# A mixture of experts: tokens sorted by expert into blocks of 128 slots, in place of every expert on every token

**Profile.** The page is one execution under the profiler, slowest core; times in us unless marked ns, Lnnn a source line. Parts: engine busy times, 40 slices in busy tenths (PEclk is TensorE's granted clock), DMA queues, the critical chain, the costliest instruction groups (busy, mean ns, idle before and its releaser), DMA issues.

```text
span 1879.7 us, 22968 instructions
## 1 busy us (share of the span) xinstructions
PE 1756.8 (93%) x7600; PEld 1426.2 (76%) x7600; DVE 972.7 (52%) x1508; ACT 453.7 (24%) x778; POOL 537.4 (29%) x323
## 2 busy tenths in 40 slices
PE   0455999999999999999999999999999999999998
PEld 0344778888888888888888888888888888888886
DVE  6888544444444444444444444444444444444444
ACT  4566312112121211212112121211212112121211
POOL 4555222323223222222323223222222323223221
PEclk9777999999999999999999999999999999999999
DMA  3011221111111111111111111111111111111112
GB/s 131 23 32 31 50 86 50 62 50 50 62 50 67 45 65 51 46 67 49 62 50 49 62 50 66 46 63 53 46 67 49 63 50 49 62 50 66 45 51 98
DMA packets 42144, 106.46 MB, mean 57 GB/s; under 512 B 2992, under 2 KB 3120, under 8 KB 42128
## 3 DMA queue, kind: packets, MB, share of 16 engines
q1 hardware_dynamic: 42128, 106.27, 16.4%
HBM read 100.43 MB, written 5.83 MB: 57 GB/s over the span
## 4 chain that ended last, share of the span: by engine, by line
PE 89%; DVE 6%; issue 2%; ACT 1%; POOL 1%; DMA 0%; DVEq 0%; ACTq 0%; POOLq 0%; SPq 0%
PE bank L793 30%; PE bank L795 30%; PE bank L794 29%; DVE ctx_s_sb L625 0%; DVE xs_sb L639 0%; ACT ctx_v_sb L369 0%; ACT xb_sb L375 0%; DVE rs_sb L572 0%; DVE xT_lo_sb L654 0%; DVE xa_sb L646 0%; DVE stat_sb L559 0%; DVE xs_sb L533 0%; DMA ctx_v_sb<-ctxT 0%; POOL rs_sb L288 0%; DVE biased_sb L752 0%
## 5 line engine op out<-in xcount | busy, mean ns | idle before, releaser
L587 DVE TENSOR_TENSOR y_sb<-bank,y_sb 128x512 f32<-128x512 f32 x800 | 550.9, 689 | 394.9 <-PE bank L795 394.9
L793 PE MATMUL bank<-xT_hi_sb,w_hi_sb 128*128 128x512 f32 x1600 | 631.9, 395 | 0.0
L795 PE MATMUL bank<-xT_hi_sb,w_lo_sb 128*128 128x512 f32 x1600 | 627.7, 392 | 0.0
L794 PE MATMUL bank<-xT_lo_sb,w_hi_sb 128*128 128x512 f32 x1600 | 624.9, 391 | 0.0
L318 POOL TENSOR_TENSOR silu_h_sb<-silu_h_sb,c_bc_sb 128x512 f32<-128x512 f32 x200 | 260.1, 1301 | 1228.5 <-ACT silu_h_sb L384 1213.8
L596 DVE SCALAR_TENSOR_TENSOR silu_h_sb<-bank,bias_h_sb,silu_h_sb 128x512 f32<-128x512 f32 x200 | 150.2, 751 | 421.8 <-PE bank L795 412.7
L795 PEld LDWEIGHTS bank<-xT_hi_sb,w_lo_sb 128*128 128x128 f32 x1600 | 301.2, 188 | 70.7
L794 PEld LDWEIGHTS bank<-xT_lo_sb,w_hi_sb 128*128 128x128 f32 x1600 | 300.9, 188 | 67.8
L793 PEld LDWEIGHTS bank<-xT_hi_sb,w_hi_sb 128*128 128x128 f32 x1600 | 300.7, 188 | 63.8
L793 PE MATMUL bank<-w_hi_sb,h_hi_sb 128*128 128x512 f32 x800 | 318.1, 398 | 5.0 <-DVE h_lo_sb L602 4.9
L358 ACT ACTIVATE h_hi_sb<-silu_h_sb 128x512 fp32r<-128x512 f32 x200 | 126.6, 633 | 792.2 <-DVE silu_h_sb L596 792.2
(11 more groups left out here) (90 smaller groups left out, 588.3 us busy)
## 6 DMA issues: line engine op xcount, KB each, us to landing
c_bc_sb<-cexp SPq DMA_DIRECT2D x200, 256.0 KB
w_raw_sb<-w_all SPq DMA_DIRECT2D x50, 769.0 KB, 4.3
ctx_v_sb<-ctxT SPq DMA_DIRECT2D x4, 1024.0 KB, 5.3
y_sb<-x SPq DMA_DIRECT2D x4, 1024.0 KB, 6.1
out<-y_sb SPq DMA_DIRECT2D x3, 1024.0 KB, 4.3
cexp<-cwT_sb SPq DMA_DIRECT2D x4, 352.0 KB
out<-y_sb SPq DMA_DIRECT2D x4, 256.0 KB, 3.5
cexp<-cwT_sb SPq DMA_DIRECT2D x4, 48.0 KB
```

What stands on the lines that cost most here:

```text
L587: V.tensor_tensor(y[:, q, :], psY[i % 2][:], y[:, q, :], ALU.add).then_inc(S["y_free"], 1)
L793: nc.tensor.matmul(out, a_hi, b_hi, start=start, stop=False)
L794: nc.tensor.matmul(out, a_hi, b_lo, start=False, stop=False)
L795: return nc.tensor.matmul(out, a_lo, b_hi, start=False, stop=stop)
```

**Timings so far.**

- time, median of 3 runs: 1880.44 us (1879.6 to 1880.56)
- span of the profiled execution: 1879.7 us
- TensorE busy: 1756.8 us, 93%
- weight loads busy: 1426.2 us, 76%
- VectorE busy: 972.7 us, 52%
- GpSimd busy: 537.4 us, 29%
- ScalarE busy: 453.7 us, 24%
- chain that ended last: TensorE 89%, VectorE 6%, issue 2%
- DMA: 106.46 MB, mean 57 GB/s

**Computes.**

```python
x = x + jnp.tanh(g_xattn[0]) * _L0_xattn_ref(_layernorm(x), ctx_2048)   # fp8-like grid, einsum 'emk,enk->emn'
xf = _layernorm(x).reshape(-1, 512)
probs = jax.nn.softmax(xf @ gate_w.T, axis=-1)
_, idx = jax.lax.top_k(probs + gate_b, 6)
cw = ...                                  # probs at idx, scattered to 16 columns, else 0
for each expert e:                        # W1, W3: 352 x 512, W2: 512 x 352
    h = silu(xf @ W1.T + B1) * (xf @ W3.T + B3)
    y = y + cw[:, e:e+1] * (h @ W2.T + B2)
z = silu(xf @ ws1.T + bs1) * (xf @ ws3.T + bs3) @ ws2.T + bs2           # hidden size 704
x = x + jnp.tanh(g_ffn[0]) * (y + z)
```

**Patch.** The dense steps now hold the shared expert alone: 6 chunks, 24 steps. Its last chunk also carries the routing weights as 17 extra rows, against which stand the biases of the down projections. After routing, the kernel counts each expert's tokens, gives each of a token's six choices a slot in a buffer of 111 x 128 rows in DRAM (each expert begins on a block boundary), and GpSimd scatters the normalised rows there by indirect DMA, with the slot numbers and weights behind each row. The buffer is filled with zeros at the start by ScalarE's queue. Then 111 blocks run. A block's expert is read from a table into registers, and the tokens are now the stationary operand and the weights the moving one. GpSimd loads and splits the weights of each expert into one of two places. The result of each block goes back to the buffer, scaled by its weight; GpSimd gathers each token's six rows and adds them to `y`, one choice at a time.

```diff
-HID = E * H + HS
-CH = -(-HID // P)
-STEPS = CH * NB
+CHS = -(-(HS + E + 1) // P)
+STEPS = CHS * NB
+NBLK = T * TOP_K // P + E - 1
+XW = D + PW
+PIECES = ((W1, 704), (W1 + 704, 704), (W3, 704), (W3 + 704, 704), (W2, 768), (W2 + 768, 768))
...
+            def prepare(e):
+                s = e % 2
+                if e == 1:
+                    pool.wait_ge(S["y_ready"], NT * STEPS)
+                if e > 1:
+                    last = pool.value_load(ends[0:1, e - 2:e - 1], min_val=1, max_val=NBLK + 1)
+                    pool.wait_ge(S["yb"], last)
+                    pool.sem_inc(S["passed"], 1)
...
+                for q, (at, size) in enumerate(PIECES):
...
+                    pool.wait_ge(raw_in[n % RAWS], 16 * (n // RAWS + 1))
+                    pool.tensor_copy(hi, src).then_inc(S["e_hi"], 1)
...
+                    pool.tensor_tensor(lo, src, hi.bitcast(F32), ALU.subtract).then_inc(S["e_done"], 1)
+                    if n + RAWS < E * len(PIECES):
+                        pool.wait_ge(S["e_done"], n + 1)
+                        load_piece(n + RAWS)
+
+            def send(i):
+                j = i % 2
+                pool.wait_ge(xn_in[j], 16 * (i // 2 + 1))
+                pool.wait_ge(S["meta_done"], i // NT + 1)
+                pool.tensor_copy(xrow[j][:, D:XW], meta[:, i, :]).then_inc(S["meta_put"], 1)
+                pool.wait_ge(S["meta_put"], i + 1)
+                for c in range(TOP_K):
+                    pool.indirect_dma_start(xs_d, bass.IndirectOffsetOnAxis(ap=pos[:, i, c:c + 1], axis=0),
+                                            xrow[j][:], None, bounds_check=NBLK * P - 1, oob_is_err=False
+                                            ).then_inc(sent[j], 16)
...
+            for g in range(2, CHS):
+                for i in range(4 * (g - 2), 4 * (g - 1)):
+                    send(i)
+                split_lo(g)
+
+            def combine(c):
...
+                pool.wait_ge(S["y_st"], whole)
...
+                def add(i):
+                    n = c * TILES + i
+                    pool.wait_ge(got[n % GB], 16 * (n // GB + 1))
+                    pool.tensor_tensor(y[:, i, :], y[:, i, :], gb[n % GB][:, 0:D], ALU.add).then_inc(S["added"], 1)
+
+                for i in range(TILES + GB - 1):
+                    if i < TILES:
...
+                        pool.indirect_dma_start(gb[n % GB][:], None, xs_d,
+                                                bass.IndirectOffsetOnAxis(ap=pos[:, i, col:col + 1], axis=0),
+                                                bounds_check=NBLK * P - 1, oob_is_err=False).then_inc(got[n % GB], 16)
+                    if i >= GB - 1:
+                        add(i - GB + 1)
+
+            for e in range(E):
+                prepare(e)
+                if e >= E - TOP_K + 2:
+                    if e == E - TOP_K + 2:
+                        pool.wait_ge(S["y_free"], 2 + NT * STEPS)
+                    combine(e - (E - TOP_K + 2))
+            combine(TOP_K - 2)
+            combine(TOP_K - 1)
...
+            xs_t = xs_d.rearrange("(n p) w -> p n w", p=P)
+            for a in range(0, NBLK, 28):
+                n = min(28, NBLK - a)
+                act.dma_start(xs_t[:, a:a + n, :], t["zero"].unsqueeze(1).broadcast_to([P, n, XW])
+                              ).then_inc(S["cleared"], 16)
...
+            def place(b):
+                ready = pe.value_load(table[0:1, bass.ds(b * 2, 1)], min_val=len(PIECES),
+                                      max_val=len(PIECES) * E)
+                off = slot(b * 2 + 1)
+                pe.wait_ge(S["e_done"], ready)
+                return off
...
+            def up_b(b, o, off, which):
...
+                for c in range(KC):
+                    hi, lo = weights(off, 0, at + c * H, H), weights(off, 1, at + c * H, H)
+                    last = three(out, xb_hi[j][:, c, :], xb_lo[j][:, c, :], hi, lo, c == 0, c == KC - 1)
...
+            def down_b(b, o, off):
...
+                for c in range(KH):
+                    hi, lo = weights(off, 0, W2 + c * D, D), weights(off, 1, W2 + c * D, D)
+                    last = three(psY[j][:], hT_hi[j][:, c, :], hT_lo[j][:, c, :], hi, lo, c == 0, c == KH - 1)
...
+            with pe.Fori(0, LOOPS) as k:
+                for o in (1, 2):
+                    before = slot(k * 4 + (o * 2 - 1))
+                    off = place(k * 2 + o)
+                    up_b(k * 2 + o, o, off, 0)
+                    tokens_T(k * 2 + (o + 1), o + 1, k + (o + 1) // 2)
+                    up_b(k * 2 + o, o, off, 1)
+                    down_b(k * 2 + (o - 1), o - 1, before)
+                    hidden_T(k * 2 + o, o)
```

More of the change, by code:

```diff
@@ new lines, in build @@
+        ident = cst[:, C_IDENT:C_IDENT + P]
+        slot_no = cst[:, C_SLOT:C_SLOT + NBLK + 1]
+        with ExitStack() as old:
+            w_raw = sb("w_raw", [P, W], stack=old)
+            w_hi0 = sb("w_hi0", [P, 3 * D], F32R, old)
+            w_lo0 = sb("w_lo0", [P, 3 * D], F32R, old)
+            with ExitStack() as older:
+                ctx_m = sb("ctx_m", [P, KC * D], stack=older)[:]
+            w_hi1 = sb("w_hi1", [P, 3 * D], F32R, old)
+            w_lo1 = sb("w_lo1", [P, 3 * D], F32R, old)
+            sh = sb("silu_h32", [P, 4, BT], stack=old)
+            h_hi = [sb(f"h_hi{j}", [P, BT], F32R, old) for j in range(2)]
+            h_lo = [sb(f"h_lo{j}", [P, BT], F32R, old) for j in range(2)]
@@ new lines, in build @@
+        hT_lo = [sb(f"hT_lo{j}", [P, KH, P], F32R) for j in range(2)]
+        yo = [sb(f"yo{j}", [P, D]) for j in range(2)]
+        gb = [sb(f"gb{j}", [P, XW]) for j in range(GB)]
+        sb("spare", [P, 2195])
+        with ExitStack() as old:
+            ctx_v = sb("ctx_v", [P, KC * D], stack=old)
+            ctx_hi = sb("ctx_hi", [P, KC, D], F32R, old)
+            ctx_lo = sb("ctx_lo", [P, KC, D], F32R, old)
+            xa = sb("xa", [P, NT, D], stack=old)
+            xb = sb("xb", [P, NT, D], stack=old)
+            gate_raw = sb("gate_raw", [P, KC, E], stack=old)
+            gate_hi = sb("gate_hi", [P, KC, P], F32R, old)
+            gate_lo = sb("gate_lo", [P, KC, P], F32R, old)
+            tri_r = sb("tri_r", [P, P], F32R, old)
+            ones_r = sb("ones_r", [P, P], F32R, old)
+            score = sb("score", [E, BT], stack=old)
+            gt = sb("gt", [P, 3, NT, E], stack=old)
+            biased = sb("biased", [P, 2, NT, E + 2], stack=old)
+            cw = sb("cw", [P, NT, P], stack=old)
+            cwT_hi = sb("cwT_hi", [P, BT], F32R, old)
+            cwT_lo = sb("cwT_lo", [P, BT], F32R, old)
+            xT_hi = sb("xT_hi", [P, KC, T], F32R, old)
+            xT_lo = sb("xT_lo", [P, KC, T], F32R, old)
@@ new lines, in build @@
+        xrow = [sb(f"xrow{j}", [P, XW]) for j in range(2)]
+        with ExitStack() as old:
+            p_mat = sb("p_mat", [P, TILES, E], stack=old)
+            eq = sb("eq", [P, NT, TOP_K, E], stack=old)
+        raw = [sb(f"raw{j}", [P, RAW]) for j in range(RAWS)]
+        b13 = sb("b13", [P, 2 * 2 * H])
+        wts = sb("wts", [P, 2 * 2 * WEXP], F32R)
+        a_hi, a_lo = h_hi, h_lo
+        xm = sh
+        xn_d = nc.dram_tensor("xn_d", [T, D], F32).ap()
+        xs_d = nc.dram_tensor("xs_d", [NBLK * P, XW], F32).ap()
@@ L149, in val @@
-        def val(k, o, per=1, extra=0):
-            return k * (BODY * per) + (o * per + extra)
+        brow = [sem(f"brow{j}") for j in range(2)]
+        xn_in = [sem(f"xn_in{j}") for j in range(2)]
+        sent = [sem(f"sent{j}") for j in range(2)]
+        raw_in = [sem(f"raw_in{j}") for j in range(RAWS)]
+        xrow_in = [sem(f"xrow_in{j}") for j in range(2)]
+        got = [sem(f"got{j}") for j in range(GB)]
+        SEED, SEEDED = 1, ("tp1", "tp2", "xmm", "gtp", "cwt_free", "psT_free", "psX_free", "yb")
@@ new lines, in build, with half, prep, wait_apart @@
+        LAG, LAGGED = 2, ("x_tp", "c_done", "ta_done", "tb_done", "yo_done")
+        block = ctx.enter_context(nc.Block())
+        def half(v, h):
+            n = KC * D // 2
+            return v[:, h * n:(h + 1) * n]
+        def prep(e, name, b, n, per):
+            e.wait_ge(S[name], b * per + n + (SEED if name in SEEDED else 0))
+        def wait_apart(e, name, value):
+            e.wait_ge(S["set_up"], SETUP)
+            e.wait_ge(S[name], value)
+        def rounds(round_):
+            for r in range(NB + 1):
+                round_(r, r < NB, r > 0, r < NB - 1)
@@ L247, in wait_apart @@
[L247 to L263, removed]
-            round_(0, True, False, True)
-            with e.Fori(1, NB - 1) as r:
-                round_(r, True, True, True)
-            round_(NB - 1, True, True, False)
-            round_(NB, False, True, False)
+                sp.dma_start(ctx_dst, ctx_t[b]).then_inc(S["ctx_in"], 16)
@@ new lines, in _, with load_tile @@
+            load_ctx(1)
+            for b in range(NB):
+                store_xn(b)
+                if b + 2 < NB:
+                    load_ctx(b + 2)
```

(201 more changed lines are left out.)

654 lines of the change are left out of this document (404 added, 250 removed).

**After the run.** The edit saved 4.9% of the run time.

The changed kernel takes 1788.39 us, median of four runs (1781.44 to 1791.54), against 1880.5 us before: a ratio of 0.951, 95% interval 0.949 to 0.953. It is faster by 92 us, where 480 us had been forecast.

The account below looks back on a forecast made before the run. TensorE was taken to bound the kernel from about 180 us on. Blocks starting at 430, plus 890 for blocks, 50 for stalls and 40 for the tail, gave 1410 us; predicted 1400 us, range 1220 to 1570.

Parts of the forecast that it names:

- The direction and its ground: Whole kernel: faster at chance 0.95, since TensorE bounds it and the change removes most of its 7200 matmuls.
- A block at 8 us: Each of 111 blocks: 7.0 us of matmuls and transposes plus 1 us for register reads and waits, 890 us in all.
- A prologue of 195 us: Before the shared expert: 180 us as before, with a 30 MB clear beside the loads and ranking added, 195 us.
- blocks from 430 us: Start of the blocks: near 430 us instead of 385, because scatters and the first expert's split lie partly on the path.
- The zero fill of 30 MB: In the prologue: clearing the slot buffer runs beside the loads; with ranking it moves 180 us to 195.
- 235 were allowed: Between prologue at 195 us and blocks near 430: shared expert's steps, scatters and the first expert's split.
- The scatters: During the shared steps: GpSimd issues 96 indirect scatters, allowed 1.5 us though no row prices one.
- Stalls of 50 us for weights: Between experts: short experts finish about as fast as GpSimd splits the next, and gathers stand between splits; 50 us.
- of the kind that was named: Among the blocks: from the thirteenth expert on, gathers stand between splits, part of the 50 us of stalls.
- A tail of 40 us: After the last block: the last of six gather passes, 16 adds at over 1.3 us each with gathers, 40 us.
- A lower clock in the blocks: TensorE's granted clock in the blocks: no term in the sum; a drop to 0.65 only in the slower case.
- The way to the slower side that was named: In every block: stalls drop the clock to 0.65, a block takes 13 us; with slow scatters 1950 us; slower 0.04.

Follow-up runs that it names:

- constant placement: Changed kernel with TensorE's block loop written out and table reads, waits and weight addresses made constants for this input; 1555.2 us, ratio to before 0.827.

**Why the forecast was wrong.**

The forecast was 1400 us (1220 to 1570); measured were 1788. The direction and its ground held: the time was bound by TensorE's 7200 dense matmuls, and putting 864 shared ones and 111 blocks of sorted tokens in their place took 580 us off its busy time. But 485 us of new TensorE idle time (123 to 608 us) took most of it back. That is the main cause of the small gain. Three things that stand in front of TensorE's work make most of the 388 us by which the forecast was missed: register reads and a loop before each block, the zero fill of the slot buffer on ScalarE's queue at the start, and the splitting of each expert's weights into high and low parts on GpSimd. With the loop and the register reads taken out of TensorE's program alone the kernel took 1555 us (233 less), with the zero fill moved to SyncE's queue alone 1727 us (61 less), with the weight splits begun earlier alone 1715 us (74 less), and with all three 1417 us. Of these 371 us 300 are idle time of TensorE, and 71 are busy time: with fewer waits its mean clock rose from 0.88 to 0.91.

Step by step, against the forecast's sum for the start of the blocks, the blocks, the stalls and the tail, 430 + 890 + 50 + 40 = 1410 us, and the profiled 1785 us:

- **A block at 8 us, of which 7.0 for matmuls and transposes and 1 for register reads and waits: the work was right, the allowance was half the size.** With constants in place of the reads and no loop, blocks came each 6.7 to 7.1 us; in the changed kernel 9.0. Over 111 blocks that is 111 us more than forecast. Written out block by block with all three reads, the kernel took 1710 us, with one read 1583: 0.71 us per block was the loop and 0.57 us each of two reads. No row of the kernel before shows either, and one microsecond was a guess where 111 repetitions made each tenth worth 11 us.
- **A prologue of 195 us and blocks from 430 us: mis-sized, by a cost that was named but put in the wrong place.** Blocks began at 521.7 us, 92 late. The zero fill of 30 MB was charged as traffic beside the loads; what it did was to hold ScalarE's queue until 90.8 us, while the prologue needed ScalarE at 14.5 us. With the fill on SyncE's queue the blocks began at 459.9 us and the kernel took 61 us less. The first matmul of the shared expert came at 277.3 us, and with the fill moved at 215.6. Of the other 30 us 22 are in the starting point: the first dense matmul of the kernel before ran at 202.2 us, where the prologue was taken to end at 180. From the first matmul of the shared expert to the blocks it took 244 us in both runs, where 235 were allowed. The scatters were sized well: 96 at 0.99 us each, one every 1.29 us within a group of six, against 1.5 allowed.
- **Stalls of 50 us for weights: the size of the split was right (about 21 us), the stall was not (149 us).** One wait of 53 us, behind a pass of gathers, is of the kind that was named; ten others make 96. It was taken that a split overlaps the expert before it. But the last down projection of an expert is issued after TensorE has waited for the next expert's weights, and GpSimd waited for that down projection before the next split: the two took turns, 30.7 us per short expert. With the splits begun before that down projection, TensorE waited 67 us less for weights (82.0 us).
- **A tail of 40 us: 13 us.** The last block's result was ready at 1771.4 us. The last pass of gathers and adds was released at 1707 us, with seven blocks still to be stored, and ended at 1755: those seven only pad this input's buffer, and the pass ran beside them. That gain of 27 us was luck; the forecast had not counted on it.
- **A lower clock in the blocks: put at nothing in the sum, about 91 us.** 111 blocks of 9.0 us and 149 us of waits for weights make 1148 us, and the blocks took 1250. Over them the granted clock was 0.87, where the dense steps before ran at 0.99. By the trace it stood at its lower level for 316 us, 182 of them while TensorE was busy; as that level is half the clock, some 91 us of busy time are lost to it (an estimate). Then the 1250 us are 778 us of matmuls at full clock, which is the forecast's 7.0 us per block, 91 for the clock, 197 of gaps, 149 for weights, 28 in which TensorE waited for hidden values, and 7 others. In the trace two VectorE operations on two SBUF operands last longer than their medians beside GpSimd's work, by 55 us in all; that they make the hidden values late is read from the trace. No run changed the clock or GpSimd's work by itself, so these shares are not tested. With constant placement only 67 us of busy time were at the lower level.

Together: 92 later start, 111 reads and loop, 99 weights, 101 for the lower clock and the late hidden values, 27 less tail, 376 us, against 375 measured over the sum. The way to the slower side that was named, a clock of 0.65 and 13 us in every block, came in a weaker form: the clock did fall with the stalls, to 0.87.

**What to carry to other kernels.**

When work moves from a static loop to blocks chosen by data, count what TensorE's program does per block beside the matmuls, in us, times the number of blocks: here a loop and three register reads stood in front of each block and cost 233 us, and only the last of the reads was partly hidden (0.25 us against 0.57). A bulk transfer belongs on a queue whose engine has nothing else to do then: here the issue of four transfers held ScalarE until 90.8 us. And where a producer waits for a consumer's last use, look whether that last use is issued behind a wait for the producer; two buffers do not overlap then.

**What the runs showed of the hardware.**

**A register read that stands in the row of TensorE's weight loads.** The view of the table's tile in the changed kernel (least, median and longest in ns):

```profile
L1257 PEldq TENSOR_LOAD <-table_sb x221: 294/299/1024, 521.1 to 1757.4; - x111
L1250 PEldq TENSOR_LOAD <-table_sb x111: 296/305/1036, 520.3 to 1756.8; - x111
```

A read lasts 0.30 us as recorded, yet each of two reads per block was worth 0.57 us of the time (1710 us with the loop written out and three reads per block, 1583 with one). The trace with the loop written out shows what else there is: the register operation behind a read (least, median and longest in ns again).

```profile
L1257 PEldq FUSED_REGOPS  x221: 146/151/156, 524.2 to 1681.8; - x111
```

In that trace the reads of a block start 0.64 us apart in the median, about what a read was worth. In the loop of the changed kernel they start 0.75 us apart. The Trainium skill, DMA: Bandwidth & Descriptors, section "Latency and other measured facts", puts the floor of a `tensor_load` at about 600 ns. The distance of two reads is near that; the read itself, at 0.294 us in the shortest case, is below it, and the measurement decides.

**VectorE held by GpSimd.** The timeline of the changed kernel, near the end:

```profile
1749.81 4.98 POOL L458 TENSOR_TENSOR y_sb<-y_sb,gb_sb 128x512 f32<-128x512 f32 x4
...
1750.25 4.56 DVE L1039 SCALAR_TENSOR_TENSOR c_tmp_sb<-xrow_sb,cst_sb 128x6 f32<-128x6 f32 x1
```

An operation on 6 elements per partition, 0.217 us in the median, takes 4.56 us and ends with GpSimd's row of four adds (1754.8 both). The Trainium skill, SBUF — State Buffer, section "SBUF: two separate sides", says that a VectorE instruction with two SBUF inputs and a GpSimd one that reads SBUF share a pair of ports by an exclusive lock, held for a whole instruction. The row agrees with the lock, and in this case VectorE's operation, begun during the first of the four adds, did not end before the last of them.

**The clock after a wait.** After TensorE had waited 11.8 us for weights, its granted clock was 0.50 for the next 3.68 us and 12 matmuls, that is 1.2 GHz, and then 1.00, 2.4 GHz (windows 1328.43 to 1332.11 us and 1332.56 to 1336.68 us of the changed kernel). Twelve matmuls took 3.7 us there; at 0.16 us each they take 1.9. The clock was 0.50 for the first 3.68 us behind each of the nine waits for weights of 9.9 us and more, so each of these cost nearly 2 us more than its length. In quiet blocks with gaps of about 2 us the clock was 0.96 on average, and 1.00 in quiet blocks without them.
